# Moving a zero fill, one block's post-attention steps and the routing arithmetic in a fused attention and mixture-of-experts kernel

### What is the reference?

```python
# x: (2, 2048, 256) f32, 16 heads of 16, 8 experts, inner width 1024
q, k, v = (shape(x @ W + b) for each of q, k, v)
scores = einsum('bhqd,bhkd->bhqk', q * scale, k) + position_bias * 8.0   # bias by relative distance, 32 buckets
ctx_out = einsum('bhqk,bhkd->bhqd', softmax(scores), v)
x = layernorm(x + ctx_out @ Wo + bo)

def geglu(x, w1, w2, w3):
    return gelu(x @ w1) * (x @ w2) @ w3
idx = argmax(x @ Wg, axis=-1)                 # top-1 of 8 experts
final = sum over e of where(idx == e, geglu(x, W1[e], W2[e], W3[e]), 0)
x = layernorm(x + geglu(x, w1s, w2s, w3s) + final)
```

### What does the change do?

Three moves. The stacks of head 1 (both batches) are requested ahead of the zero fill of the routed scratch, and the loop over heads begins at head 2. The later steps of block 1 (normalise, two turns, router) leave the last chunk of attention for tiles 0 and 1 of the shared expert; the other steps of blocks 0 and 1 shift by one chunk, and those of block 2 are placed from tile 1 to tile 3. The pieces of routing arithmetic are taken in every place behind the last step of stage A (tile 23, place 0), where they had places 0 and 2 of each tile from tile 24 on; the rank count on PE moves from place 1 of tile 24 to place 2 of tile 23.

```diff
-           KC + 8: [(0, "normalise"), (0, X1_T[0])], KC + 9: [(0, X1_T[1]), (0, ROUTER)],
-           KC + 10: [(1, CTX_T[0])], KC + 11: [(1, CTX_T[1])], KC + 12: [(1, PROJECT[0])], KC + 13: [(1, PROJECT[1])],
-           KC + 15: [(1, "normalise"), (1, X1_T[0]), (1, X1_T[1]), (1, ROUTER)]}
-
-
-A_PLACES = {(0, 0): CTX_T[0], (0, 2): CTX_T[1], (1, 0): PROJECT[0], (1, 2): PROJECT[1],
-            (2, 0): "normalise", (2, 1): X1_T[0], (2, 2): X1_T[1], (3, 0): ROUTER}
+           KC + 8: [(0, "normalise"), (0, X1_T[0])], KC + 9: [(0, X1_T[1])], KC + 10: [(0, ROUTER)],
+           KC + 11: [(1, CTX_T[0])], KC + 12: [(1, CTX_T[1])], KC + 13: [(1, PROJECT[0])], KC + 14: [(1, PROJECT[1])]}
+
+
+NEXT_A = {(0, 0): CTX_T[0], (0, 2): CTX_T[1], (1, 0): PROJECT[0], (1, 2): PROJECT[1],
+          (2, 0): "normalise", (2, 1): X1_T[0], (2, 2): X1_T[1], (3, 0): ROUTER}
+A_PLACES = {}
+for a_block in range(EARLY_A, NBLK):
+    for (tile_j, tile_at), a_k in NEXT_A.items():
+        A_PLACES[(a_block - EARLY_A) * JB + tile_j, tile_at] = (a_block, a_k)
+A_PLACES.update({(0, 0): (1, "normalise"), (0, 1): (1, X1_T[0]), (0, 2): (1, X1_T[1]), (1, 0): (1, ROUTER),
+                 (1, 1): (2, CTX_T[0]), (1, 2): (2, CTX_T[1]), (2, 0): (2, PROJECT[0]), (2, 1): (2, PROJECT[1]),
+                 (2, 2): (2, "normalise"), (3, 0): (2, X1_T[0]), (3, 1): (2, X1_T[1]), (3, 2): (2, ROUTER)})
+LAST_A = max(A_PLACES)
...
+            def reload_stacks(h, b):
+                sp.wait_ge(av_done, h * (BATCH * KC) + (b + 1 - BATCH) * KC + CREDIT_AV)
+                load_stacks(h, b)
+
+            for b in range(BATCH):
+                reload_stacks(1, b)
+
             for lines in (sorted_x_d, sorted_y_d[SURE_TILES * P:, :]):
                 tiles = lines.rearrange("(t p) c -> p t c", p=P)
                 sp.dma_start(tiles, zeros[:, :].unsqueeze(1).to_broadcast(list(tiles.shape))).then_inc(zero_filled, 16)
-            with sp.Fori(1, HEADS) as h:
+            with sp.Fori(2, HEADS) as h:
                 for b in range(BATCH):
-
-                    sp.wait_ge(av_done, h * (BATCH * KC) + (b + 1 - BATCH) * KC + CREDIT_AV)
-                    load_stacks(h, b)
+                    reload_stacks(h, b)
...
@@ DVE, the shared tiles
                 def beside(at):
-                    if ahead < NBLK:
-                        a_evac(ahead, A_PLACES.get((j, at)))
-                    elif at != 1:
+                    if (n, at) in A_PLACES:
+                        a_evac(*A_PLACES[n, at])
+                    elif (n, at) > LAST_A:
                         next(routes, None)
...
@@ PE, the shared tiles
                 def beside(at):
-                    k = A_PLACES.get((j, at), "normalise")
-                    if ahead < NBLK and k != "normalise":
-                        a_step(ahead, k)
-                    elif (ahead, j, at) == (NBLK, 0, 1):
+                    a, k = A_PLACES.get((n, at), (0, "normalise"))
+                    if k != "normalise":
+                        a_step(a, k)
+                    elif (n, at) == (LAST_A[0], 2):
                         count_rows()
```

More of the change, by code:

```diff
@@ L903, in _ @@
             for n in range(TILES):
-                a, j = divmod(n, JB)
-                ahead = a + EARLY_A
                 def beside(at):
-                    if ahead < NBLK:
-                        a_evac(ahead, A_PLACES.get((j, at)))
+                    if (n, at) in A_PLACES:
+                        a_evac(*A_PLACES[n, at])
                 def middle():
```

### What does the profiler show before the change?

The page is one execution under the profiler, slowest core; times in us unless marked ns, Lnnn a source line. Parts: engine busy times, 40 slices in busy tenths (PEclk is TensorE's granted clock), DMA queues, the critical chain, the costliest instruction groups (busy, mean ns, idle before and its releaser), DMA issues.

```text
span 1895.7 us, 33337 instructions
## 1 busy us (share of the span) xinstructions
PE 1745.8 (92%) x10895; PEld 970.2 (51%) x10896; DVE 661.7 (35%) x1504; ACT 1161.8 (61%) x1434; POOL 403.4 (21%) x245
## 2 busy tenths in 40 slices
PE   7977999999999999999999989999997999999950
PEld 6822222222222222222222478888886887888840
DVE  6832222222222222222222344444452333333335
ACT  2367999999999999999999522222221222222210
POOL 5325000000000000000000023200024887365026
PEclk9988999999999999999999889999998999999985
DMA  7998432433424334243342020000002434031015
GB/s 188 327 209 242 60 63 36 66 47 51 65 34 66 54 45 66 34 64 59 40 66 45 12 89 12 12 12 12 1 34 70 150 103 150 24 115 67 28 50 144
DMA packets 137778, 142.62 MB, mean 75 GB/s; under 512 B 77792, under 2 KB 112224, under 8 KB 133728
## 3 DMA queue, kind: packets, MB, share of 16 engines
q1 hardware_dynamic: 124160, 102.21, 27.1%
q0 software_dynamic: 11248, 39.16, 6.4%
q10 hardware_dynamic: 2320, 0.57, 0.2%
HBM read 99.50 MB, written 42.40 MB: 75 GB/s over the span
## 4 chain that ended last, share of the span: by engine, by line
PE 81%; POOL 5%; SPq 4%; DMA 3%; issue 2%; DVE 2%; ACT 2%; POOLq 0%; ACTq 0%; DVEq 0%
PE psum L1431 25%; PE psum L1415 21%; PE psum L1506 17%; PE psum L1517 9%; PE psum L1526 3%; POOL y_rows L794 2%; SPq L595 2%; ACT probs L867 2%; POOL sorted_x_d L768 2%; PE psum L1465 2%; PE psum L1340 2%; DMA x_stage<-sorted_x_d 1%; PE psum L1460 1%; PE psum L1470 1%; POOL w_parts L715 1%
## 5 line engine op out<-in xcount | busy, mean ns | idle before, releaser
L867 ACT ACTIVATE probs<-psum 128x1024 f32<-128x1024 f32 x1024 | 942.7, 1134 | 50.4 <-DVE psum L1088 42.8
L1431 PE MATMUL psum<-probs,v_stack 128*32 128x512 f32 x4096 | 550.3, 610 | 0.0
L1415 PE MATMUL psum<-q_stack,k_stack 64*128 64x512 f32 x2048 | 460.2, 496 | 28.4 <-DMA v_stack<-v_d 11.6
L1415 PEld LDWEIGHTS psum<-q_stack,k_stack 64*128 64x128 f32 x2048 | 189.6, 185 | 565.0 <-ACT probs L867 540.2
L1088 DVE TENSOR_TENSOR psum<-psum,band 128x256 f32<-128x256 f32 (+3 forms) x608 | 217.2, 359 | 701.0 <-PE psum L1415 695.1
L1506 PE MATMUL psum<-w_parts,xt_hi 128*128 (+1 forms) x1088 | 349.3, 402 | 8.4 <-issue 3.9
L893 ACT ACTIVATE hidden<-psum 128x512 f32<-128x512 f32 x136 | 81.2, 597 | 335.9 <-PE psum L1506 335.9
L1506 PEld LDWEIGHTS psum<-w_parts,xt_hi 128*128 128x128 f32 x1088 | 201.5, 189 | 59.4 <-issue 16.4
L1506 PE MATMUL psum<-w_parts,xt_lo 128*128 (+1 forms) x544 | 215.2, 396 | 0.0
L1517 PE MATMUL psum<-w_parts,ht_hi 128*128 (+1 forms) x1088 | 204.4, 289 | 4.4 <-issue 2.6
L1174 DVE TENSOR_TENSOR hidden<-hidden,psum 128x512 f32<-128x512 f32 x136 | 93.5, 688 | 289.0 <-ACT hidden L893 289.0
(11 more groups left out here) (180 smaller groups left out, 983.0 us busy)
## 6 DMA issues: line engine op xcount, KB each, us to landing
w_raw<-in_L_ffn_W POOLq DMA_DIRECT2D x24, 1024.0 KB, 7.5
k_stack<-k_d SPq DMA_DIRECT2D x64, 256.0 KB
q_stack<-q_d SPq DMA_DIRECT2D x64, 128.0 KB
k_stack<-k_d SPq DMA_DIRECT2D x64, 128.0 KB
k_stack<-far_d SPq DMA_DIRECT2D x64, 112.0 KB
sorted_x_d<-zeros SPq DMA_DIRECT2D x1, 5120.0 KB, 38.9
x_stage<-sorted_x_d SPq DMA_DIRECT2D x37, 128.0 KB, 2.1
sorted_y_d<-y_sb SPq DMA_DIRECT2D x36, 128.0 KB, 1.7
```

What stands on the lines that cost most here:

```text
L867: nc.scalar.activation(probs[:, at:at + 2, :], score_buf[BUF[n]], ACT.Exp).then_inc(exp_done, 1)
L1415: last = mm(buf[:, slot, :], k_stack[par][group, kc * P:(kc + 1) * P], q_stack[par][group, at:at + BLK], start=True, stop=True)
L1431: last = mm(p_acc[b][VCOLS * qb:VCOLS * (qb + 1), :], v_stack[b][:, kc, :], probs[:, c % RING * QB + 2 * half + slot, :], start=kc == 0, s ...
```

### What were the times without the change?

| what | value |
|---|---|
| median of 3 runs | 1896.69 us (1892.49 to 1897.83) |
| profiled execution, own time | 1898.24 us |
| profiled span | 1895.7 us |
| PE busy | 1745.8 us (92%) |
| ACT busy | 1161.8 us (61%) |
| DVE busy | 661.7 us (35%) |
| GpSimd (POOL) busy | 403.4 us (21%) |
| mean granted PE clock | 0.964 |
| `L1415 <- DMA v_stack`, PE idle | 11.6 us, once |
| `L1494 <- DMA x_stage`, PE idle | 12.6 us in 5 times, longest 10.2 us |

### What was predicted before the run?

Each of the three touched places was taken to hold an idle stretch of the engine that bounds it, ScalarE in the heads. Gains of 11 + 5.5 + 11.3, about 28 us, gave 1869 us, range 1861 to 1879.

### What happened to the run time?

Run time went down by 1.5%.

The changed kernel took 1866.0 us (median of 4 runs, 1862.24 to 1871.11) against 1895.26 us for the kernel before, a ratio of 0.9848 (95% interval 0.9823 to 0.9873). The profiled execution of the changed kernel is its longest run (1871.11 us, span 1869.0); lines of a second profiled execution of it (span 1859.6) stand beside it where the two differ.

What follows compares the result with a forecast made beforehand.

Steps and rivals of the forecast that it cites:

- Zero fill: Head 1's start: the fill holds the sync queue 33.69 us; with the stacks ahead of it, 12 us of ScalarE idle time goes.
- Head 2's stacks: Start of head 2, near 227 us: the later fill would delay its first stacks by a microsecond or two; charged 1 us.
- Block 1's tail: Second projection to first shared tile: 13.2 us of serial work shrinks to about 4, 9 us less; net 5.5 us.
- 1.8 us for its up projection at the full clock: First shared tile: the first up projection perhaps takes 5.58 instead of 7.38 us, 1.8 us more saved.
- 4.1 us given back in the tiles: Shared expert tiles: two turns and a router cost about 2.7 us, and tile 0 a 1.4 us wait for the normalisation.
- the wait for the normalisation in tile 0: Tile 0 of the shared expert has no down projection to hide the normalisation, so a 1.4 us wait is given back.
- Routing: Before the first routed tile: the scatter ends 15 us sooner against PE, whose 10.2 us wait vanishes; net 11.3 us.
- a slow down projection: Behind the first routed load: the down projection takes 5.12 us where other tiles take 2.85; 2.3 us saved.
- the rank count: After the last router: PE meets it right behind the routing arithmetic, giving 1.2 us back.
- The counter case of the prediction: Later fill holds up head 2's stacks, tripled routing places starve PE in three tiles: over 30 us, near 1903 us; slower 0.01.

### Why was the prediction right, and where its steps missed?

The changed kernel took 1866.0 us against 1895.26 us, ratio 0.9848; forecast were 1869 us and a gain of 28 us from three moves. The main cause of the gain is the removal of two waits of TensorE for DMA, 11.6 us for head 1's v stack and 10.2 us for the first routed rows, each with a few microseconds of slow matmuls behind it; a smaller third part comes from 10 us of serial work at the end of attention, half of which returns later.

**Zero fill: the size was near, the mechanism was half of it.** The prediction put the late stacks down to the order in the sync queue, which the fill held for 33.69 us, and booked 12 us less 1. (It also called 7.51 us TensorE's wait for v_stack; that is the time from the last stack's request to its landing, and TensorE stood idle for 11.6 us.) With the fill put back ahead of the stacks the wait came back (11.9 us) and the kernel took 0.66% or 0.82% more than in the two sets of runs of the changed kernel, some 12.5 or 15.5 us. But with the fill issued from GpSimd instead, at 134 us where it had been 130, the stacks were requested as early as in the changed kernel (the last at 149.6 us) and landed at 185.4; the wait was 15.7 us and the ratio 0.9915, the same as with the fill first in the sync queue (0.9914). So a free sync queue alone was worth nothing here: the fill's 6 MB went through the same full DMA engines ahead of the stacks or among them (busy share 1.04 between 140 and 170 us). What helps is that these bytes move behind the need. The Trainium skill, in "DMA: Bandwidth & Descriptors", section "Issuing engines are not separate DMA queues", says that transfers of the scalar, sync or gpsimd engine "will ultimately run on the same 16 DMA engines and interleave with each other". The trace of the run with GpSimd agrees: the last stack took 35.84 us from request to landing while the fill came from another engine's queue, and 20.37 us without the fill.

The trace before had a row that could have warned: its DMA share between 140 and 160 us was 1.05, so the queue wasn't the only thing in the way. But the share alone doesn't tell the two cases apart. In the changed kernel it is 1.04 over the same stretch, as the weights are still under way, and the stacks land 20.37 us after their request and 0.2 us late. What differs is which bytes stand ahead of the stacks. The gain was had with no margin.

**Head 2's stacks.** The prediction charged 1 us for the fill delaying them. The charge was not needed: in the changed kernel the fill held the queue for 16.5 us (180.2 to 196.7 us) and the stacks were requested from 207 us on, with no wait for them. That it would run faster than in 33.7 us without the other loads was right.

**What no step foresaw: DVE and GpSimd meet at the end of head 0.** The profiled execution of the changed kernel gained only 8.8 us in attention (948.36 to 939.55 us), since one multiplication of DVE between the heads took 4.49 us where others take 0.42. With the same program it took 0.88 us in another execution, and attention 935.45 us, a gain of 12.9. Moving the fill past head 2's stacks left it at 4.22 us, so the fill isn't the cause. The traces show what it waited for. The multiplication reads both inputs from SBUF (the profile's rows print operands in PSUM, the accumulators' memory, as psum), and in four executions it started while GpSimd split the shared expert's weights: it took 4.49, 4.22, 1.24 and 0.88 us, and each time it ended 0.28 or 0.29 us after the GpSimd operation did. In the four other executions, the kernel before among them, it started after the GpSimd operation had ended or just as it ended, and took 0.42 or 0.43 us. Another DVE operation with two inputs in SBUF does the same in the kernel before: the low part of x, 0.42 us as a rule, took 1.75 us at 1141.14 us and ended 0.29 us after a GpSimd addition. DVE's additions to the scores, which work on PSUM, kept their 0.43 us beside the same weight splits. So the first move has a price of its own: it brought the end of head 0 from 191 to 178 us, into GpSimd's splitting, which now lasts to 182 us. No run moved GpSimd's work away.

**Block 1's tail: right in sum, by terms that missed and cancelled.** Booked were 9 us saved ahead of the first shared tile, 1.8 us for its up projection at the full clock, and 4.1 us given back in the tiles; this makes 6.7, booked as 5.5 since the 1.8 us were only a perhaps. Measured in the stages: 10.03 us saved; the up projection stayed at 7.40 us in the profiled execution and took 5.85 in another, so the 1.8 us came only sometimes; 5.1 to 6.5 us given back over the tiles, where 4.1 were booked. The term that was too small is the wait for the normalisation in tile 0, booked as 1.4 us: it was 2.7 us in both executions. It came with a slow second up projection (6.35 against 5.58 us) in one of them and without it (5.63) in the other. With the steps put back the kernel took 1869.64 us, a ratio of 0.9877, which is 5.5 to 8.5 us over the changed kernel, with intervals that overlap. A further 2.9 or 5.9 us, which no term stood for, came ahead of block 1's second projection, and the granted clock goes with them: it was 0.77 over 29.7 us in the kernel before, and in the changed kernel 0.87 over 27 us in one execution and 1.00 over 24 us in the other, so that in the first two part of the time was at the lower of the clock's two levels, 1.2 GHz. With the steps put back it was 0.87 over 26.7 us. Whether the new places raise the clock isn't shown. The wait for block 0's normalisation doesn't decide it: it was 0.9 us in both executions of the changed kernel.

**Routing: right in mechanism and size.** The prediction expected the scatter of the rows to start some 15 us sooner against TensorE; it started 28.2 us behind the last router's logits where it had been 43.3, 15.1 us sooner. Booked were 10.2 us of waiting and 2.3 us of a slow down projection, less 1.2 us for the rank count, net 11.3. The stage from the last router to the first routed tile went from 93.91 to 81.68 us, 12.2; the down projection behind the load took 2.86 us and not 5.12, and the rank count's wait grew from 0.7 to 1.8 us, 1.1 us as booked. With the arithmetic put back in two places a tile the wait was 10.4 us again and the stage 92.63 us. The counter case of the prediction, that more pieces a tile starve TensorE (it said tripled; they went from two to three), didn't come: between the last router and the first routed tile the rank count's 1.8 us is the longest wait.

**The sum.** In the profiled execution the stages change by -8.8, -2.9, -10.0, +6.5, -12.2 and +0.8 us (with the start), together -26.7; in the second by -12.9, -5.9, -10.0, +5.1, -12.2 and -0.1, together -36.1; the medians moved by 29.3 and 33.3 us. That the forecast of 28 us came so close is in part luck: the 2.9 us or more ahead of block 1's second projection, for which no term stood, made good what the tiles cost beyond the booked 4.1, and attention gained 8.8 or 12.9 us, on either side of the booked 11. Single executions of one kernel differ by as much as most of the terms missed, through the clock and through that one DVE operation.

### What carries over to other kernels?

Before moving a request ahead of a bulk transfer, read the DMA share of the stretch: where it is near 1, an earlier request or another engine's queue may change nothing, and the question is which bytes stand ahead of the ones that are needed. Then read from request to landing in the new place; a wait that is down to 0.2 us is a wait that any new load brings back. For serial work at the end of a stage, book what it costs where it is put, especially in a first tile that has nothing to hide it: here half of the 10 us came back. Ask also what the earlier work will now run beside: here it met GpSimd's weight splits. When one operation takes ten times its usual time, compare its end with the ends of the operations on the other engines, in more than one execution, before calling it chance.

### What did the runs show of the hardware?

A 5 MB fill took 38.9 us from request to landing beside other loads and 21.5 us nearly alone; handed to GpSimd, it took 47.3 us beside them, though issuing it cost GpSimd 2 us.

A DVE multiplication of two inputs in SBUF took 0.42 us alone and up to 4.49 us when it started while GpSimd ran a TENSOR_TENSOR of its own on SBUF; in all four such executions it ended 0.28 or 0.29 us after the GpSimd operation. DVE operations on PSUM kept their time beside the same GpSimd operations (score additions, 0.43 us).
